# VectorE's instruction order inside a head of the first attention

## The chip, the cores and the metric

One Trainium2 chip; the same program runs on all 8 of its NeuronCores, two to each of the four sequences of 512 tokens, with no exchange between them; both cores of a pair compute the first attention for all 512 tokens. The metric is the time of one execution in device microseconds, and it is that of the slowest core. Five engines of a core run their own instruction queues in order and meet only in semaphores: TensorE (PE), VectorE (DVE), ScalarE (ACT), GpSimd (POOL) and SyncE (SP), which here issues all DMAs.

## The reference

A two-layer language-model tower on 512-wide tokens, in float32. Only the first attention is touched by the change:

```python
q = rmsnorm(hidden_states @ wq_a.T, q_norm_w) @ wq_b.T        # 16 heads, 128 + 64 (rope) wide
kv = hidden_states @ wkv_a.T                                   # 128 latent + 64 rope
q_pe = apply_rope(q_pe, cos, sin); k_pe = apply_rope(k_pe, cos, sin)
kv_dec = rmsnorm(kv_c, kv_norm_w) @ wkv_b.T                    # k_nope, v of each head
scores = jnp.einsum('bqhd,bkhd->bhqk', qf, kf) * SCALE         # causal
probs = jax.nn.softmax(scores, axis=-1)
attn = jnp.einsum('bhqk,bkhd->bqhd', probs, v)
h = h + attn.reshape(B, S, NH * D_V) @ wo.T
```

A feed-forward with 8-bit rounded weights follows (`_quant_dequant`: largest absolute value of a weight row, division by 127, rounding), then the second attention and a feed-forward with ternary weights, whose scale is the mean of the absolute weights.

## The kernel before

**Stages.** A core first makes the token table and the weight products, then runs the first attention (some 100 to 338 us of the span), the first feed-forward, the second attention and the last feed-forward. The change lies in the first attention alone, in `a_dve`, the VectorE program of that stage.

**A head.** The 512 tokens are 4 query tiles of 128; tile i sees (i + 1) x 128 keys. Each float32 product is made of three TensorE passes over a high and a low part (`split_product`): the high part is a copy by ScalarE (`..._high`), the low part is the difference, by VectorE (`..._low`). For head h the steps are: `scores` of the 4 tiles (tiles 0 and 1 together); `tile_max` (VectorE, NMX), `tile_exp` (ScalarE, PR and its sum), `tile_recip` (VectorE, RSUM), `normalise` (GpSimd, PR); `turn` (TensorE transposes), `turned_high` (PTH) and `turned_low` (PTL); `values` (the product with the latent values, in bank QB), `out_high` (OTH) and `head_out` (OTL); `project`, which adds the head's output into four banks. Meanwhile `query_latent` and `query_high`/`query_low` (QNH, QNL) make the next head's queries, and `query_rope`, `rope`, `rope_high`, `rope_low` (QPF, QPS) turn a half of the rope queries, three halves ahead: `halves_by(h)` = min(16, 3 + h). Heads 0 to 12 have one such half each, heads 13 to 15 none.

TensorE's order in head h, written out by hand: scores of tile 2, `values(h - 1)`, scores of tile 3, turn 1, latent query of h + 1, projection of h - 1 (two tiles), turn 2, rope query, projection (other two tiles), turn 3, scores of tiles 0 and 1 of h + 1. `values` waits for `turned_low(h, u, 3)`, the scores of tile 3 for the exponential of tile 1, the latent query for `head_out`.

**The work beside it.** In every head VectorE also makes passes over the feed-forward weights, `weight_dve(eng, h, j)`, j = 0 to 4: in heads 0 to 5 the row maxima of pieces (FAM, `weight_peak`, 5 a head), in head 6 the scales (`weight_scales`, at j = 0), in heads 8 to 15 the rounding of pieces that GpSimd has multiplied by their scales in the head before (W1Q and W2Q, `weight_round`, j = 0 to 2). The pieces pass through a ring FW of three buffers, which SP fills. From head 4 to head 14 ScalarE sums absolute weights (`sum_act` on WVO, three a head), the first of the three between `turned_high(h, u, 2)` and `turned_high(h, u, 3)`.

SP's queue is in order too. Behind head h on VectorE stands this piece of it:

```python
def ring_load(eng, i):
    if i >= RING:
        eng.wait_ge(fw_used, i - RING + 1)     # the piece three before is maximised or rounded
def weight_sync(eng, h):                       # run for h + 1
    for i in head_pieces(h):
        ring_load(eng, i)
    for i in head_sums(h - 1):
        sum_load(eng, i)                       # the WVO loads that sum_act of this head waits for
    ...
# then, for the next h:
    head_weights(eng, h % 2, h)                # WQ: split by GpSimd at the end of this head
```

So in a head with rounding, SP issues three ring loads (each behind one `weight_dve`), then the three loads for ScalarE's sums, then the query weights WQ of the head after the next, then rope weights WR every second head. GpSimd's order in a head is: four `normalise`, the value weights' low part (heads 0 to 6; later VectorE's, `weights_low`), three `weight_mul` (heads 7 to 15, on FW pieces and the scales SW), `split_weights` (WH, WL from WQ), `split_rope_weights` (every second head).

## Time and profile before

| | |
|---|---|
| median of 3 runs | 534.2 us (531.91 to 535.67) |
| the profiled execution | 531.6 us; span of its slowest core 529.8 us, 1.8 us lie around it |
| TensorE busy | 468.8 us (88%) |
| VectorE busy | 369.3 us (70%) |
| ScalarE busy | 256.6 us (48%) |
| GpSimd busy | 194.9 us (37%) |

Busy time is the sum over an engine's instructions, a share of the span; it says nothing yet of who waits for whom. In the rows below L1095 is `turned_low`, L1074 `rope_low`, L1081 `tile_max`, L1087 `tile_recip`, L1053 `query_low`, L828 `weight_peak`, L861 `weight_round`, L795 `sum_act`, L1172 `turned_high`. Times are us from the start of the span; a row gives the start, the duration, the engine and the line, and in brackets how long the engine was idle before it and what ended that.

### The profile page before, as it was taken

What the parts mean: (1) busy time and instruction counts of PE and PEld (TensorE: products, weight loads), DVE (VectorE), ACT (ScalarE), POOL (GpSimd) and SP (SyncE); (2) the same over time, 40 slices, a digit from 0 to 9 for tenths busy, and PEclk for the clock granted to TensorE, in tenths of its full rate; (3) what the DMA queues carried; (4) which work ended last, traced back from release to release, by engine and by line L of the source; (5) the groups of instructions that cost most, each with busy time, mean ns of one, the idle gap of its engine ahead of it and who ended that gap; (6) DMA issues with size and microseconds to landing.
All of it is one profiled execution on the core that took longest, in us unless ns stands there. A gap on an engine that the chain in (4) does not pass through costs nothing.

```text
span 529.8 us, 7908 instructions; the slowest of 8 cores (516.2 to 529.8 us)
## 1 busy us (share of the span) xinstructions
PE 468.8 (88%) x2740; PEld 341.9 (65%) x2740; DVE 369.3 (70%) x787; ACT 256.6 (48%) x582; POOL 194.9 (37%) x252
## 2 busy tenths in 40 slices
PE   3799988679999889799999999789898969999896
PEld 1345455557777677678778888545444448999473
DVE  5995422878888887888788856677576767885353
ACT  3254355244445555554655555323323578885153
POOL 0011124043442435567565664673333402330111
PEclk9989999879999999998888888878789999998999
DMA  7962584244545658366434443483000004551001
GB/s 216 274 183 57 150 244 127 76 110 114 128 110 140 164 149 217 98 172 144 117 109 148 115 136 100 169 241 116 0 0 1 1 1 159 160 163 38 0 1 40
DMA packets 36406, 62.10 MB, mean 117 GB/s; under 512 B 3984, under 2 KB 17296, under 8 KB 36112
## 3 DMA queue, kind: packets, MB, share of 16 engines
q1 hardware_dynamic: 36224, 61.35, 40.5%
q10 hardware_dynamic: 144, 0.26, 0.3%
q8 instruction: 22, 0.36, 0.3%
q14 instruction: 16, 0.13, 0.1%
HBM read 57.90 MB, written 3.70 MB: 116 GB/s over the span
## 4 chain that ended last, share of the span: by engine, by line
PE 49%; DVE 24%; ACT 11%; DMA 6%; issue 3%; POOL 3%; SPq 2%; PEldq 1%; POOLq 0%; ACTq 0%; PEld 0%; DVEq 0%
PE PS L1229 6%; PE PS L1231 5%; PE PS L1230 5%; DVE QPF L1065 4%; DVE QPS L1074 4%; PE PS L2089 4%; PE PS L624 3%; PE PS L650 3%; DVE NMX L1081 3%; DMA wqk_scr<-WQKE 3%; PE PS L1556 3%; ACT PR L1183 2%; PE PS L1755 2%; PE PS L1781 2%; PE PS L1756 2%
## 5 line engine op out<-in xcount | busy, mean ns | idle before, releaser
L1031 POOL TENSOR_SCALAR PR<-PR,RSUM 128x128 f32<-128x128 f32 (+1 forms) x64 | 35.0, 555 | 92.7 <-DVE RSUM L1087 92.5
L1183 ACT ACTIVATE PR<-PS,NMX 128x128 f32<-128x128 f32 (+1 forms) x64 | 33.5, 526 | 55.8 <-DVE NMX L1081 55.6
L856 POOL TENSOR_TENSOR FW<-FW,SW 128x704 f32<-128x704 f32 (+1 forms) x27 | 44.6, 1678 | 5.4 <-DMA SW<-scale_scr 4.8
L1229 PE MATMUL PS<-OPS,QNH 128*128 128x128 f32 (+1 forms) x64 | 26.6, 415 | 13.6 <-ACT PR L1183 9.4
L1172 ACT ACTIVATE PTH<-PS 128x256 fp32r<-128x256 f32 (+2 forms) x48 | 23.5, 490 | 27.5 <-PE PS L1288 27.5
L948 POOL TENSOR_SCALAR GW<-GW,WSC 128x1024 f32<-128x1024 f32 x16 | 18.6, 1164 | 46.6 <-DMA GW<-in_c_fc 28.3
L1095 DVE TENSOR_TENSOR PTL<-PS,PTH 128x256 fp32r<-128x256 f32 (+2 forms) x48 | 26.5, 552 | 8.6 <-ACT PTH L1172 8.1
L2089 PE MATMUL PS<-VB,PT 128*128 128x33 f32 x256 | 30.1, 273 | 0.8 <-DVE RS L1936 0.8
L2089 PEld LDWEIGHTS PS<-VB,PT 128*128 128x128 f32 x256 | 29.8, 192 | 1.3 <-issue 1.2
L1081 DVE TENSOR_REDUCE NMX<-PS 128x1 f32<-128x128 f32 (+1 forms) x64 | 29.3, 478 | 0.6 <-PE PS L1276 0.5
L1229 PE MATMUL PS<-VOH,OTH 128*128 128x512 f32 x64 | 27.1, 424 | 1.6 <-DVE OTL L1103 1.6
L1065 DVE TENSOR_TENSOR QPF<-PS,TRIG 32x256 f32<-32x256 f32 x64 | 26.9, 420 | 2.0
L795 ACT ACTIVATE WVO<-WVO 128x512 f32<-128x512 f32 x32 | 20.0, 626 | 16.4 <-DMA WVO<-in_c_projT 8.3
L609 PE MATMUL PS<-WKV,WQN 128*128 128x128 f32 x96 | 15.3, 299 | 13.9 <-DMA WOT<-in_woT 9.1
L1231 PE MATMUL PS<-VOH,OTL 128*128 128x512 f32 x64 | 26.5, 414 | 0.0
L1288 PE MATMUL PS<-CST,PR 128*128 128x128 f32 x144 | 25.5, 289 | 1.1 <-DVE PTL L1095 0.9
L1230 PE MATMUL PS<-VOL,OTH 128*128 128x512 f32 x64 | 26.4, 412 | 0.0
L1229 PE MATMUL PS<-PTH,OPS 128*128 128x256 f32 (+1 forms) x66 | 22.5, 341 | 3.6 <-DVE PTL L1095 3.6
L1087 DVE RECIPROCAL RSUM<-SUM 128x1 f32<-128x1 f32 x64 | 8.8, 156 | 23.4 <-ACT PR L1183 23.2
L624 PE MATMUL PS<-MSK,TAB 128*32 128x512 bf16 x384 | 23.8, 386 | 0.9 <-DVE MSK L497 0.9
L609 PEld LDWEIGHTS PS<-WKV,WQN 128*128 128x128 f32 x96 | 12.9, 205 | 17.4 <-DMA WOT<-in_woT 9.1
L1229 PE MATMUL PS<-OPS,WH 128*128 128x512 f32 x48 | 22.0, 457 | 2.1 <-DVE OTL L1103 2.1
(252 smaller groups left out, 1416.3 us busy)
## 6 DMA issues: line engine op xcount, KB each, us to landing
FW<-in_w_gate_up SPq DMA_DIRECT2D x22, 256.0 KB, 3.1
FW<-in_w1T SPq DMA_DIRECT2D x16, 352.0 KB, 3.4
WOT<-in_woT SPq DMA_DIRECT2D x16, 256.0 KB, 5.0
WVO<-in_c_fc SPq DMA_DIRECT2D x16, 256.0 KB, 5.3
WVO<-in_c_projT SPq DMA_DIRECT2D x16, 256.0 KB, 4.7
GW<-in_c_fc SPq DMA_DIRECT2D x8, 512.0 KB, 3.9
GW<-in_c_projT SPq DMA_DIRECT2D x8, 512.0 KB, 3.7
SW<-scale_scr SPq DMA_DIRECT2D x2, 1664.0 KB, 9.2
```

The costliest lines, as they stand in the source:

```text
L609: mm = eng.matmul(PS[:, QK_BANK, k * P:(k + 1) * P], WQN[:, u, k * P:(k + 1) * P], WKV[:, u, 0, :], start=True, stop=True)
L624: mm = eng.matmul(PS[32 * r:32 * r + 32, n % 2, :], TAB[:, part, q, :], MSK[:, q, r * S:(r + 1) * S], start=(q == 0 and part == 0), stop=( ...
L856: eng.tensor_tensor(w, w, piece_rows(i)[0], ALU.mult).then_inc(fw_mul, 1)
L1031: eng.tensor_scalar(PR[:, i, 0:(i + 1) * P], PR[:, i, 0:(i + 1) * P], RSUM[:, u, i:i + 1], 1.0, ALU.mult, ALU.mult).then_inc(pn_ready, 1)
L1065: eng.tensor_tensor(QPF[other:other + ROPE // 2, :], rope_psum(j)[r:r + ROPE // 2, :], TRIG[r:r + ROPE // 2, 1, q], ALU.mult).then_inc(qp_ ...
L1081: eng.tensor_reduce(NMX[:, u, i:i + 1], PS[:, bank, col:col + (i + 1) * P], AX, ALU.max, negate=True)\
L1095: eng.tensor_tensor(PTL[:, 0:i + 1, i * P:(i + 1) * P], PS[:, PTB, col:col + (i + 1) * P].rearrange("p (k q) -> p k q", q=P), PTH[:, 0:i + ...
L1183: eng.activation(PR[:, i, 0:(i + 1) * P], PS[:, bank, col:col + (i + 1) * P], ACT.Exp, bias=NMX[:, u, i:i + 1], accum_out=SUM[:, u, i:i + ...
L1229: eng.matmul(out, lhs[0], rhs[0], start=start, stop=False, skip_group_check=skip)
L1230: eng.matmul(out, lhs[0], rhs[1], start=False, stop=False, skip_group_check=skip)
L1231: return eng.matmul(out, lhs[1], rhs[0], start=False, stop=stop, skip_group_check=skip)
L2089: mm = eng.matmul(PS[:, 6 + m % 2, r * (HD + 1):(r + 1) * (HD + 1)], PT1[:, m % 3, r, c * P:(c + 1) * P], VB[:, c, hp, :], start=(c == 0), ...
```

## The change

VectorE's list of a head is put in another order; no instruction is added or taken away. The first pass over the weights goes from the head's start to behind the maximum of tile 3 and the rope low part; that maximum goes ahead of all passes over the weights; `rope_low` goes from the end of its head to the place behind the maximum of tile 3 of the next head; the second pass goes behind `turned_low(h, u, 1)`, the third behind `query_low` and `weights_low`.

```diff
                 if h == 0:
                     rope(2)
-                weight_dve(eng, h, 0)
                 tile_max(h, u, 2)
-                tile_recip(h, u, 0)
-                tile_recip(h, u, 1)
-                tile_recip(h, u, 2)
+                for i in range(TT - 1):
+                    tile_recip(h, u, i)
                 if h:
                     head_out(h - 1, 1 - u)
+                tile_max(h, u, 3)
+                for j in range(halves_by(h - 1), halves_by(h)) if h else (2,):
+                    rope_low(j)
+                weight_dve(eng, h, 0)
+                tile_recip(h, u, 3)
+                turned_low(h, u, 1)
                 weight_dve(eng, h, 1)
-                tile_max(h, u, 3)
-                tile_recip(h, u, 3)
-                weight_dve(eng, h, 2)
-                if h == 0:
-                    rope_low(2)
-                turned_low(h, u, 1)
                 if more:
                     query_low(h + 1, 1 - u)
                 if h >= VO_POOL:
                     weights_low(eng, h)
+                weight_dve(eng, h, 2)
                 weight_dve(eng, h, 3)
                 turned_low(h, u, 2)
                 for j in range(halves_by(h), halves_by(h + 1)):
...
                 if not more:
                     head_out(h, u, 0)
                 turned_low(h, u, 3)
-                for j in range(halves_by(h), halves_by(h + 1)):
-                    rope_low(j)
                 if more:
                     tile_max(h + 1, 1 - u, 0)
                     tile_max(h + 1, 1 - u, 1)
```

## Rows read from the trace of the kernel before

**Rows 1.** The page: its head line and the granted clock by slices.
```profile
span 529.8 us, 7908 instructions; the slowest of 8 cores (516.2 to 529.8 us)
...
PEclk9989999879999999998888888878789999998999
```

**Rows 2.** Spans and mean granted clock of two cores.
```profile
core 2: 527.0 us, clock 0.963
core 4: 529.8 us, clock 0.920
```

**Rows 3.** Busy time (count) by engine in head 10, core 4; then clock, DMA share, GB/s.
```profile
254.50:269.90 15.40, 15.05 (x80) 12.86 (x79) 12.65 (x27) 8.60 (x25) 10.53 (x11) 0.81 0.48 135
```

**Rows 4.** VectorE in time order, core 4, from head 1 into head 2.
```profile
133.67 0.87 DVE L1074 TENSOR_TENSOR QPS<-QPF,QPS 64x256 fp32r<-64x256 f32 x2
134.46 0.61 DVE L1081 TENSOR_REDUCE NMX<-PS 128x1 f32<-128x128 f32 x2
135.10 0.69 DVE L828 TENSOR_REDUCE FAM<-FW 128x1 f32<-128x512 f32 x1
...
140.21 0.16 DVE L1087 RECIPROCAL RSUM<-SUM 128x1 f32<-128x1 f32 x1 [0.85 <-ACT PR L1183]
```

**Rows 5.** TensorE in time order, core 4, head 2: where it was idle.
```profile
136.22 0.47 PE L1229 MATMUL PS<-OPS,QNH 128*128 128x512 f32 x1 [0.40 <-ACT PR L1183]
...
147.91 0.50 PE L1229 MATMUL PS<-PTH,OPS 128*128 128x512 f32 x1 [0.31 <-DVE PTL L1095]
```

**Rows 6.** VectorE in time order, core 4, heads 7 to 9 and 12 to 13.
```profile
220.99 2.74 DVE L1074 TENSOR_TENSOR QPS<-QPF,QPS 64x256 fp32r<-64x256 f32 x2 [0.20 <-ACT QPS L1164]
...
236.73 0.69 DVE L1095 TENSOR_TENSOR PTL<-PS,PTH 128x512 fp32r<-128x512 f32 x1
...
244.68 0.51 DVE L861 TENSOR_SCALAR W1Q<-FW 128x704 bf16<-128x704 f32 x1
...
245.93 0.69 DVE L1053 TENSOR_TENSOR QNL<-PS,QNH 128x512 fp32r<-128x512 f32 x1 [0.21 <-ACT QNH L1158]
...
252.75 0.69 DVE L1095 TENSOR_TENSOR PTL<-PS,PTH 128x512 fp32r<-128x512 f32 x1 [1.30 <-ACT PTH L1172]
...
297.69 0.69 DVE L1095 TENSOR_TENSOR PTL<-PS,PTH 128x512 fp32r<-128x512 f32 x1
...
305.60 0.41 DVE L861 TENSOR_SCALAR W2Q<-FW 128x512 bf16<-128x512 f32 x1
```

**Rows 7.** ScalarE in time order, core 4, end of head 9.
```profile
251.50 0.63 ACT L795 ACTIVATE WVO<-WVO 128x512 f32<-128x512 f32 x1 [3.75 <-DMA WVO<-in_c_fc]
...
252.13 0.58 ACT L1172 ACTIVATE PTH<-PS 128x512 fp32r<-128x512 f32 x1
```

**Rows 8.** SP's DMA issues in time order, core 4, head 9.
```profile
239.97 5.57 SPq L760 DMA_DIRECT2D FW<-in_w1T  x3
245.66 0.36 SPq L789 DMA_DIRECT2D WVO<-in_c_fc  x1
```

**Rows 9.** VectorE, core 4, head 14, which has no rope low part ahead of it.
```profile
311.41 0.69 DVE L1095 TENSOR_TENSOR PTL<-PS,PTH 128x512 fp32r<-128x512 f32 x1 [1.88 <-ACT PTH L1172]
...
318.55 0.41 DVE L861 TENSOR_SCALAR W2Q<-FW 128x512 bf16<-128x512 f32 x1
...
320.23 0.69 DVE L1053 TENSOR_TENSOR QNL<-PS,QNH 128x512 fp32r<-128x512 f32 x1 [0.70 <-ACT QNH L1158]
```

**Rows 10.** VectorE, core 2, the same head.
```profile
311.66 0.69 DVE L1095 TENSOR_TENSOR PTL<-PS,PTH 128x512 fp32r<-128x512 f32 x1 [4.11 <-ACT PTH L1172]
...
318.96 0.69 DVE L1053 TENSOR_TENSOR QNL<-PS,QNH 128x512 fp32r<-128x512 f32 x1 [0.22 <-ACT QNH L1158]
```

**Rows 11.** GpSimd in time order, core 4, heads 4, 7 and 9.
```profile
175.84 0.51 POOL L290 TENSOR_SCALAR WH<-WQ 128x384 fp32r<-128x384 f32 x1 [4.65 <-DMA WQ<-wqk_scr]
...
218.09 5.36 POOL L856 TENSOR_TENSOR FW<-FW,SW 128x704 f32<-128x704 f32 x3 [4.77 <-DMA SW<-scale_scr]
...
253.77 0.51 POOL L290 TENSOR_SCALAR WH<-WQ 128x384 fp32r<-128x384 f32 x1 [2.61 <-DMA WQ<-wqk_scr]
```

## Prediction

> **What bounds the kernel now.** I began with the page's head line and its row of granted clocks [rows 1], then the spans of the cores [rows 2]: the time is that of core 4, whose span of 529.8 us is 2.8 us above core 2's, and core 4 is also the one with the low clock, 0.92 in the mean. The table of busy time by head shows where: in head 10 TensorE was granted 0.81 of its full 2.4 GHz and was busy 15.05 of 15.40 us [rows 3]; the page's row shows the same from about 235 to 340 us, after 100 us at full clock with TensorE busy in most of every head. So there are two kinds of head. At full clock, TensorE in time order shows short gaps: in head 2 it waits 0.40 us for an exponential and 0.31 us for `turned_low(3)` [rows 5]. At 0.81 it hardly waits.
>
> Next I looked at what VectorE does where TensorE waits. Call the end of `turned_low(h, u, 3)` the handover: from there `values(h)` can start. Ahead of the maxima of the next head stands the rope low part, 0.87 us for its two instructions [rows 4], and behind them the first pass over the weights. That is what the change takes aside: the order on VectorE delays the exponentials, and TensorE's 0.40 us is the end of that delay. VectorE also has holes, such as the 0.85 us before a reciprocal [rows 4].
>
> Last I asked what else ends on the handover, and this decides the case. In heads 8 to 14 ScalarE waits for a DMA into WVO, for 3.75 us in head 9, does that sum, and only then the high part of tile 3: 251.50, then 252.13 to 252.71 us [rows 7]. VectorE stands idle for it (1.30 us) and the handover is at 252.75 + 0.69 = 253.44 us [rows 6]. So from the landing to the handover it is 1.94 us, all in a row. The DMA's issue at 245.66 us comes right after the third ring load, which started with the first at 239.97 and could be issued at 245.54 at the latest [rows 8], that is when VectorE's third rounding of the head had ended, 244.68 + 0.51 = 245.19 us [rows 6]. From there to the landing it took 251.50 - 245.19 = 6.31 us. Thus in head 9: third rounding, 6.31 us of DMA (a ring piece, then the sum's piece), 1.94 us, handover, with no slack. The same sum over the five heads 9 to 13 of core 4 leaves a slack of 0 to 0.7 us, 0.2 in the mean.
>
> **What the change does to that chain.** The third rounding now ends, after the handover, at 245.19 - 237.42 = 7.77 us in head 9 and 306.01 - 298.38 = 7.63 us in head 13 [rows 6]; the mean over the five is 7.76. After the change it stands behind `query_low` and `weights_low`. When can `query_low` end? It hangs on TensorE, which from the handover does the values, the scores of tile 3, turn 1 and the latent query. Head 14 shows that chain without a rope low part ahead of it, as every head will have it: at clock 0.81 it ends at 320.23 + 0.69 - 312.10 = 8.82 us [rows 9], at full clock at 318.96 + 0.69 - 312.35 = 7.30 us [rows 10]. Then the value weights' low part, an instruction of QNL's size, 0.69 us [rows 6], which overlaps the next by 0.1, so 0.6 us, and a rounding of 0.4 to 0.5 us [rows 6]. Third rounding: 9.9 us after the handover at 0.81, 8.35 us at full clock. All DMAs behind it on SP move too: the sum loads, WQ, WR.
>
> - Heads 9 to 13 at 0.81: 9.9 - 7.76 = 2.14 us later, less the slack of 0.2: +1.95 us a head, +9.7 us in all. At full clock: +0.6 - 0.2 = +0.4 (to -0.4 on cores where the slack is about 1 us), +2 us in all.
> - Head 14 has no rope low part to win back: third rounding before at 318.55 + 0.41 - 312.10 = 6.86 us [rows 9], after at 9.8, slack 0.8: +2.2 us (+2.4 at full clock).
> - The gain that was meant is inside these numbers: the maxima start at the handover, and the roundings' early place is what is paid for it.
>
> **Heads 0 to 3.** No sums there, so the chain is VectorE and TensorE. Off the path go 0.8 us of rope low part and 0.6 of a maximum pass ahead of tile 2's [rows 4]; TensorE's idle time in a head of 13.9 to 14.2 us is 0.6 to 0.9 us [rows 5], the most that can come. But the fourth pass needs the ring piece whose buffer the first one frees: first pass now done some 5.6 us after the handover (estimate: values 2.1, the output's high and low part 1.4, then on VectorE a maximum 0.7, the rope low part 0.8 and the pass 0.6 [rows 4]), 3.1 us to landing by the page's list of DMA issues, so 8.7 us, where VectorE would be ready for it at 8.1: a new wait of 0.6 us on an engine with about 13.2 us of work. Each of the three heads gains 0.1 to 0.7 us. Sum: -1 us (0 to -2.5).
>
> **Heads 4 to 8.** Gains: the rope low part there takes up to 2.74 us [rows 6]; in the new place, behind tile 3's maximum, GpSimd has done its first three `normalise` and waits. It moves off the path; TensorE's idle time here, some 9 us over the five heads, bounds it. Losses: in head 4 GpSimd already waits 4.65 us for WQ until 175.84 [rows 11], and WQ is issued behind the second pass, which moves from about 5 to 7.3 us after the handover: `normalise` of head 5 comes up to 3 us late. In head 6 the scales move back by 4.6 us, with WQ and WR behind them on SP: 1 to 3 us in head 7. In head 7 the first `weight_mul` waits 4.77 us for SW until 218.09 [rows 11]; SW is issued behind a sum load of head 6's end, so it moves by 1 us at most, but it holds back the next `normalise` whatever VectorE does. Sum: 0 us (-4 to +5), each side being some five heads of about 1 us.
>
> **GpSimd in heads 8 to 12.** WQ lands some 2.2 us after the first sum's piece (253.77 against 251.50 us [rows 7, 11]); with its split of 1.6 us (3.4 with the rope weights, heads 8 and 10) it just meets the next `normalise`: 0 in odd heads, +0 to +1.5 in heads 9 and 11. I take +1.
>
> **Contention by a page of the Trainium skill.** The two QPS instructions took 0.87 us in head 1 and 2.74 us in head 7 with a GpSimd multiplication beside them [rows 4, 6, 11]. "SBUF — State Buffer", section "SBUF: two separate sides", says that a VectorE instruction with two SBUF inputs and a GpSimd instruction exclude each other for the whole instruction. By that rule the change frees VectorE of several us in heads 4 to 12, and the trace agrees for these rows. It speaks for the change; it would decide if nothing else ended on the handover, and that is the first rival.
>
> **The sum.** On core 4, if 0.81 is granted from head 9 on as now: +9.7 + 2.2 - 1 + 0 + 1 = +11.9 us. A core at full clock: 2 + 2.4 - 1 + 0 + 1 = +4.4 us, from core 2's 527.0, that is 531.4, +1.6 us against the present slowest. The clock is a grant and need not fall at the same place; with heads 9 and 10 at full clock core 4 loses 3.1 us less. I take +8 us on the profiled 531.6 us (span 529.8 plus the 1.8 us around it), 539.6; the median of the runs shown lies 2.6 us above that execution, so 534.2 + 8 = **542 us**. The first feed-forward and what follows get the same work and are only shifted.
>
> **Rivals.**
> 1. *Faster.* SP's loads have more room than I give them (landing 3.3 instead of 4 to 6 us after the third rounding, as happens in single heads), and the chain stays under the handover. Then TensorE's idle time, 13.5 us over the attention on core 4 by its bracketed rows, is what there is to win; half of it: 534.2 - 7 = 527 us. For: in cores with 1 us of slack the chain binds in two heads of six. Against: in head 9, 12 and 13 of core 4 it ends on the handover to 0.02 us. It decides where landing follows the rounding by less than 3.3 us. Chance 0.14.
> 2. *Only the full-clock price.* The chain binds, but the 0.81 stretch becomes short or moves to another stage: +0 to +4, 536 us. For: six of eight cores show no such stretch in the attention. Against: cores 4 and 5 both do, for 100 us. Chance 0.3.
> 3. *More.* GpSimd's late splits (heads 5, 7, 8, 9, 11) each stop turn 1 for 1 to 3 us, on top: 542 + 8 = 550 us. Chance 0.1. It decides once WQ lands later than 15 us after the handover.
> 4. The change does nothing because VectorE is not the bound: the idle brackets ending on DVE rows [rows 5] speak against it; it falls inside rival 2.
>
> The forecast has 0.46 (539 to 547 us).
>
> **Range and chances.** A measurement of this kernel tells about 1% (5.3 us) from no change. Faster by over 1%, below 528.9: rival 1, 0.13. Slower by over 1%, above 539.5: forecast and rival 3 without a small edge, 0.54. The rest, 0.33. The range 530 to 549 leaves out most of rival 1 and half of rival 3.
>
> **What would show it.** In the changed trace: the rope low part at 0.87 us in all heads (right about contention); ScalarE's waits for WVO longer than 3 us in nearly all of heads 8 to 14 and the handover 1.95 us behind each landing; the third rounding 8.3 or 9.9 us after the handover by the clock; heads 13 and 14 some 2 us longer each, the clearest mark; GpSimd waiting for WQ and its first `normalise` of a head following without idle time. If those heads keep their 13.7 and 13.2 us, or the third rounding comes before 8 us, the step on TensorE's chain is wrong. If the waits for WVO are longer but the handover does not move, then DMA landing was not the bound. The prediction as a whole fails if the clock grant changes much, which no row of before can tell.

## The result and the profile after

The change made the kernel slower: 562.8 us (median of 4 runs, 560.14 to 569.65) against 533.1 us (529.17 to 535.67) for the kernel before beside it, a ratio of 1.055 with a 95% interval of 1.046 to 1.064. The profiled execution took 562.77 us. In some runs the cores of one die show a lower granted clock and the time is some per cent longer: the medians here are over all runs of a kernel, the ratios leave those runs out. The forecast was 542, with 549 as the upper end; the direction was as forecast, the size was not.

In the changed kernel the lines behind the edit have moved up by three: `turned_high` is L1169, `tile_exp` L1180, the products L1226 to L1228; the lines up to L1103 keep their numbers.

The page of the kernel after, to be read against [rows 1]: TensorE is busy for about as long as before (470.9 us), but for 84% of a longer span instead of 88%, and in the row of granted clocks the long stretch at 8 has become dips to 7 and 8 from about 170 us on.

```profile
span 560.9 us, 7902 instructions; the slowest of 8 cores (542.7 to 560.9 us)
...
PE 470.9 (84%) x2734; PEld 346.2 (62%) x2740; DVE 364.9 (65%) x787; ACT 254.3 (45%) x582; POOL 190.5 (34%) x252
...
PEclk9999999799998998789978899899889967699999
```

The spans of single cores of the kernel after, against [rows 2]: core 2 went from 527.0 to 554.2 us, core 4 from 529.8 to 560.9.

```profile
core 2: 554.2 us, clock 0.941
...
core 4: 560.9 us, clock 0.930
```

So the loss is on every core (19 to 37 us, 27 on core 2 and 31 on core 4), not on the two with the low clock alone. Where it lies shows in the time from one handover to the next (the end of `turned_low(h, u, 3)`), which I took from VectorE's rows of all 8 cores and averaged; us, for heads 1 to 15, then the handover of head 15 from the span's start:

| kernel | 1 | 2 | 3 | 4 | 5 | 6 | 7 | 8 | 9 | 10 | 11 | 12 | 13 | 14 | 15 | end |
|---|---|---|---|---|---|---|---|---|---|---|---|---|---|---|---|---|
| before | 13.9 | 14.2 | 13.9 | 14.3 | 15.4 | 14.0 | 14.2 | 17.3 | 15.4 | 14.7 | 15.4 | 14.3 | 13.9 | 12.0 | 11.5 | 333.1 |
| after | 14.6 | 14.0 | 14.0 | 15.8 | 16.6 | 12.9 | 14.6 | 24.2 | 18.5 | 17.9 | 18.6 | 17.2 | 16.3 | 15.9 | 11.8 | 361.7 |
| e1, passes late only | 14.4 | 13.6 | 14.6 | 15.2 | 16.5 | 13.6 | 14.3 | 22.4 | 18.0 | 18.0 | 17.1 | 16.1 | 16.6 | 16.3 | 11.5 | 357.2 |
| e2, passes early | 13.0 | 13.2 | 13.0 | 13.4 | 14.4 | 12.4 | 12.9 | 18.8 | 14.0 | 13.8 | 14.1 | 13.2 | 12.4 | 11.9 | 11.1 | 320.6 |
| e5, early from head 7 | 14.2 | 13.9 | 14.2 | 15.3 | 16.3 | 12.5 | 15.3 | 20.1 | 13.7 | 13.7 | 13.8 | 13.2 | 12.6 | 11.7 | 11.2 | 330.8 |
| e7, filler products | 14.3 | 14.1 | 14.2 | 15.9 | 16.7 | 12.9 | 14.4 | 23.4 | 18.4 | 16.3 | 16.6 | 15.8 | 15.3 | 15.4 | 10.7 | 353.2 |
| e10, third one place up | 14.2 | 14.1 | 14.0 | 15.7 | 16.4 | 12.7 | 13.7 | 20.7 | 16.5 | 16.4 | 15.9 | 15.2 | 14.5 | 14.0 | 10.8 | 344.1 |
| e11, SW first | 13.0 | 13.2 | 13.0 | 13.4 | 14.7 | 12.8 | 13.4 | 14.2 | 14.1 | 13.7 | 13.8 | 13.2 | 12.0 | 11.8 | 11.1 | 315.9 |

Of the 28.6 us that the last handover is later, 14.9 lie in heads 9 to 13, 3.9 in head 14, 6.9 in head 8, 2.7 in heads 4 and 5, 0.7 in heads 1 to 3; head 6 is 1.1 us shorter.

**Heads 9 to 14.** The waits of the kernel after, core 4, from 102 to 370 us (engine, line, what it waited for: us in total, times, longest):

```profile
POOL WH L290 <- DMA WQ<-wqk_scr: 43.4, 13, 8.1
...
PE PS L1226 <- DVE PTL L1095: 29.9, 13, 4.0
DVE PTL L1095 <- ACT PTH L1169: 28.2, 11, 6.4
...
ACT WVO L795 <- DMA WVO<-in_c_projT: 28.1, 5, 6.1
...
ACT WVO L795 <- DMA WVO<-in_c_fc: 22.9, 4, 6.2
```

Before, over the attention, ScalarE's two kinds of wait for WVO came to 8.3 and 7.8 us, and TensorE's wait for the low part of tile 3 to 3.6. They now are 51.0 and 29.9. That is the chain that the prediction named. One head of it, head 9 on core 4, in the order in which it runs. VectorE in time order, where the sum's own rows answer to [rows 6]:

```profile
245.09 0.69 DVE L1095 TENSOR_TENSOR PTL<-PS,PTH 128x512 fp32r<-128x512 f32 x1 [2.92 <-ACT PTH L1169]
...
250.65 0.69 DVE L1081 TENSOR_REDUCE NMX<-PS 128x1 f32<-128x512 f32 x1
251.37 1.07 DVE L1074 TENSOR_TENSOR QPS<-QPF,QPS 64x256 fp32r<-64x256 f32 x2
252.48 0.53 DVE L861 TENSOR_SCALAR W1Q<-FW 128x704 bf16<-128x704 f32 x1
...
253.51 0.74 DVE L861 TENSOR_SCALAR W1Q<-FW 128x704 bf16<-128x704 f32 x1
254.50 0.69 DVE L1053 TENSOR_TENSOR QNL<-PS,QNH 128x512 fp32r<-128x512 f32 x1 [0.25 <-ACT QNH L1155]
255.11 0.68 DVE L1010 TENSOR_TENSOR VOL<-WVO,VOH 128x512 fp32r<-128x512 f32 x1
255.71 0.52 DVE L861 TENSOR_SCALAR W1Q<-FW 128x704 bf16<-128x704 f32 x1
...
263.24 0.69 DVE L1095 TENSOR_TENSOR PTL<-PS,PTH 128x512 fp32r<-128x512 f32 x1 [3.28 <-ACT PTH L1169]
```

SP's issues in the same head, against [rows 8]:

```profile
253.03 3.55 SPq L760 DMA_DIRECT2D FW<-in_w1T  x3
256.70 0.36 SPq L789 DMA_DIRECT2D WVO<-in_c_fc  x1
257.16 1.11 SPq L789 DMA_DIRECT2D WVO<-in_c_projT  x2
258.32 0.51 SPq L278 DMA_DIRECT2D WQ<-wqk_scr  x1
```

And ScalarE at the head's end, against [rows 7]:

```profile
262.00 0.63 ACT L795 ACTIVATE WVO<-WVO 128x512 f32<-128x512 f32 x1 [5.92 <-DMA WVO<-in_c_fc]
...
262.63 0.58 ACT L1169 ACTIVATE PTH<-PS 128x512 fp32r<-128x512 f32 x1
```

The reader is to follow the times: handover 245.78; third rounding ends 256.23, that is 10.45 us after it (7.77 before); the sum's load follows it on SP at 256.70 and lands at 262.00, 5.77 us behind the rounding; the next handover is at 263.93, 1.93 us behind the landing. Over heads 9 to 13 of all 8 cores (40 heads) I took the same three terms, the period being their sum:

| kernel | third rounding after the handover | from there to the landing | landing to handover | period | `query_low` ends |
|---|---|---|---|---|---|
| before | 7.79 | 4.43 | 2.50 | 14.72 | 9.18 |
| after | 10.36 | 5.41 | 1.93 | 17.70 | 9.30 |
| e1, passes late only | 10.78 | 4.45 | 1.93 | 17.16 | 8.96 |
| e2, passes early | 6.65 | 4.49 | 2.37 | 13.51 | 7.94 |
| e7, filler products | 9.45 | 5.10 | 1.93 | 16.48 | 8.24 |
| e10, third one place up | 8.09 | 5.68 | 1.93 | 15.70 | 8.73 |

1.93 is the shortest way from the landing to the handover (sum, high part, low part). The mean stands on it after the change: in each of these heads, on each core, nothing but this chain ends on the handover, with no slack.

**TensorE's clock.** TensorE in time order, core 4, at the start of the same head, with one product of head 12's start behind it:

```profile
245.84 0.80 PE L1226 MATMUL PS<-PTH,OPS 128*128 128x512 f32 x1 [3.18 <-DVE PTL L1095]
...
299.44 0.50 PE L1226 MATMUL PS<-PTH,OPS 128*128 128x512 f32 x1 [3.19 <-DVE PTL L1095]
```

and the stretches behind those two waits (us; busy time and count of PE, PEld, DVE, ACT, POOL; then the granted clock, DMA share, GB/s):

```profile
245.80:247.00 1.20, 1.16 (x3) 0.97 (x4) 0.97 (x3) 1.10 (x3) 0.00 (x0) 0.50 0.50 158
247.00:249.00 2.00, 2.00 (x10) 1.91 (x8) 0.49 (x3) 1.71 (x8) 1.75 (x3) 0.53 0.05 14
249.00:251.00 2.00, 1.61 (x10) 1.08 (x8) 0.99 (x2) 0.60 (x1) 1.92 (x4) 1.00 0.00 0
...
299.40:300.60 1.20, 1.16 (x4) 0.97 (x5) 0.98 (x3) 1.18 (x5) 0.00 (x0) 0.79 0.05 8
300.60:302.60 2.00, 2.00 (x10) 2.00 (x10) 0.49 (x3) 1.52 (x8) 1.69 (x3) 0.50 0.00 0
```

Behind a wait of 3.2 us the granted clock stood at 0.50, the level of 1.2 GHz, for some 3 us of `values` and the scores of tile 3, which lie on the way to the latent query and so to `query_low` and the third rounding. At 299.40 the fall came a little after the work had begun again. "TensorE: Matmul & The Clock Gate" in the Trainium skill, Part 1, says that TensorE is let down to half its clock after idling and gets the full clock back with sustained work; the trace agrees for these two heads. Over all 8 cores and heads 9 to 14, 40 of the 48 waits (1.74 to 5.95 us long) had the clock at 0.50 in the second stretch of 1.5 us behind them. Behind the other eight (1.52 to 3.24 us), such as that of 3.24 us before 263.99 on core 4, it stayed at 1.00, so the fall doesn't follow every such wait. Between the handovers of heads 0 and 15 each core stood at 0.50 for 25 to 48 us, against 0 to 7 us before. The 0.81 of before (some 100 us of this stage on cores 4 and 5) was granted on no core here.

**Head 8 and heads 4 and 5.** GpSimd in time order, core 4 ([rows 11] of before), and the product that waits for it:

```profile
176.54 0.52 POOL L290 TENSOR_SCALAR WH<-WQ 128x384 fp32r<-128x384 f32 x1 [8.12 <-DMA WQ<-wqk_scr]
...
222.83 5.00 POOL L856 TENSOR_TENSOR FW<-FW,SW 128x704 f32<-128x704 f32 x3 [10.00 <-DMA SW<-scale_scr]
...
229.59 0.64 POOL L1031 TENSOR_SCALAR PR<-PR,RSUM 128x128 f32<-128x128 f32 x1
```

```profile
230.73 0.47 PE L1282 MATMUL PS<-CST,PR 128*128 128x128 f32 x1 [4.84 <-POOL PR L1031]
```

The scales' load came 4.7 us later than before (222.83 against 218.09; by the table, 2.1 us had been lost on the mean core by the handover of head 6), and behind the three multiplications and the split of WQ GpSimd's first `normalise` of head 8 (229.59) came too late: TensorE stood idle for 4.84 us in turn 1. In head 4 the split of the query weights waited 8.12 us instead of 4.65.

**What the change did gain** can be read too. VectorE's rope low part over the attention, grouped by line, kernel after (busy us, mean ns, then idle time before it); before, 29 rows came to 19.4 us, 670 ns each:

```profile
L1074 DVE TENSOR_TENSOR QPS<-QPF,QPS 64x256 fp32r<-64x256 f32 x28 | 13.8, 492 | 2.4 <-ACT QPS L1161 1.6
```

### The profile page after: what moved, and what is told of

Same layout as the page of the kernel before. It is cut to its first block, busy times and chain, and to the rows that moved or that the text cites. A ratio compares the mean times of both kernels' runs of the same rounds, so it can differ in the third digit from the quotient of the medians.

```text
span 560.9 us, 7902 instructions; the slowest of 8 cores (542.7 to 560.9 us)
## 1 busy us (share of the span) xinstructions
PE 470.9 (84%) x2734; PEld 346.2 (62%) x2740; DVE 364.9 (65%) x787; ACT 254.3 (45%) x582; POOL 190.5 (34%) x252
## 4 chain that ended last, share of the span: by engine, by line
PE 33%; DVE 26%; DMA 16%; ACT 10%; POOL 5%; issue 5%; SPq 2%; PEldq 1%; POOLq 0%; ACTq 0%; PEld 0%; DVEq 0%
DMA WVO<-in_c_projT 4%; PE PS L1226 3%; DMA WVO<-in_c_fc 3%; PE PS L2086 3%; PE PS L650 3%; PE PS L1228 3%; PE PS L1227 3%; PE PS L1553 3%; DMA SW<-scale_scr 3%; DVE QPF L1065 2%; PE PS L624 2%; DVE PTL L1095 2%; DVE QPS L1074 2%; DMA FW<-in_w_gate_up 2%; DVE MSK L497 2%
## 5 line engine op out<-in xcount | busy, mean ns | idle before, releaser
L856 POOL TENSOR_TENSOR FW<-FW,SW 128x704 f32<-128x704 f32 (+1 forms) x27 | 41.7, 1554 | 38.6 <-DMA FW<-in_w1T 19.1
L1226 PE MATMUL PS<-PTH,OPS 128*128 128x256 f32 (+1 forms) x66 | 24.6, 372 | 29.9 <-DVE PTL L1095 29.9
L1180 ACT ACTIVATE PR<-PS,NMX 128x128 f32<-128x128 f32 (+1 forms) x64 | 33.0, 521 | 34.8 <-DVE NMX L1081 34.7
L2086 PE MATMUL PS<-VB,PT 128*128 128x33 f32 x256 | 34.6, 294 | 2.3 <-DVE RS L1933 1.6
L2086 PEld LDWEIGHTS PS<-VB,PT 128*128 128x128 f32 x256 | 34.4, 216 | 3.2 <-issue 3.1
L1226 PEld LDWEIGHTS PS<-PTH,OPS 128*128 128x128 f32 x66 | 14.9, 225 | 32.7 <-DVE PTL L1095 31.7
L1169 ACT ACTIVATE PTH<-PS 128x256 fp32r<-128x256 f32 (+2 forms) x48 | 23.4, 488 | 24.7 <-PE PS L1285 24.6
L1226 PE MATMUL PS<-OPS,QNH 128*128 128x128 f32 (+1 forms) x64 | 26.9, 421 | 4.3 <-DVE QPS L1074 2.8
L1226 PE MATMUL PS<-VOH,OTH 128*128 128x512 f32 x64 | 25.7, 402 | 2.0 <-DVE OTL L1103 2.0
L1922 DVE TENSOR_REDUCE NM<-PS 128x2 f32<-128x1024 f32 x16 | 19.5, 1220 | 11.8 <-PE PS L2062 11.8
L624 PE MATMUL PS<-MSK,TAB 128*32 128x512 bf16 x384 | 25.2, 404 | 1.6 <-DVE MSK L497 1.6
L1228 PE MATMUL PS<-VOH,OTL 128*128 128x512 f32 x64 | 25.3, 395 | 0.0
L1227 PE MATMUL PS<-VOL,OTH 128*128 128x512 f32 x64 | 25.1, 392 | 0.0
L1228 PE MATMUL PS<-PTH,OPS 128*128 128x256 f32 (+1 forms) x66 | 24.8, 376 | 0.0
L1285 PEld LDWEIGHTS PS<-CST,PR 128*128 128x128 f32 x144 | 17.8, 143 | 10.9 <-issue 6.4
## 6 DMA issues: line engine op xcount, KB each, us to landing
SW<-scale_scr SPq DMA_DIRECT2D x2, 1664.0 KB, 10.2
```

What stands on the lines that cost most here:

```text
L624: mm = eng.matmul(PS[32 * r:32 * r + 32, n % 2, :], TAB[:, part, q, :], MSK[:, q, r * S:(r + 1) * S], start=(q == 0 and part == 0), stop=( ...
L856: eng.tensor_tensor(w, w, piece_rows(i)[0], ALU.mult).then_inc(fw_mul, 1)
L1180: eng.activation(PR[:, i, 0:(i + 1) * P], PS[:, bank, col:col + (i + 1) * P], ACT.Exp, bias=NMX[:, u, i:i + 1], accum_out=SUM[:, u, i:i + ...
L1226: eng.matmul(out, lhs[0], rhs[0], start=start, stop=False, skip_group_check=skip)
L1227: eng.matmul(out, lhs[0], rhs[1], start=False, stop=False, skip_group_check=skip)
L1228: return eng.matmul(out, lhs[1], rhs[0], start=False, stop=stop, skip_group_check=skip)
```

## The experiments

Theory A, the prediction's: late passes, the third above all, hold back SP's queue and with it the sums' load, ScalarE and the handover. Rivals: that the new order of maxima and rope low parts costs it (B), or that ScalarE or GpSimd is held by something else (C). The first four ran on one chip beside before at 535.25 us, e5 to e8 beside 534.24, e9 to e11 beside 531.77, e12 beside 531.36 (medians). A ratio is to the kernel before.

**e1: only the passes moved.** The kernel before, with its three passes at the places that they have after.

```diff
-                weight_dve(eng, h, 0)
                 tile_max(h, u, 2)
...
-                weight_dve(eng, h, 1)
                 tile_max(h, u, 3)
-                tile_recip(h, u, 3)
-                weight_dve(eng, h, 2)
                 if h == 0:
                     rope_low(2)
+                weight_dve(eng, h, 0)
+                tile_recip(h, u, 3)
                 turned_low(h, u, 1)
+                weight_dve(eng, h, 1)
...
+                weight_dve(eng, h, 2)
                 weight_dve(eng, h, 3)
```

> The kernel before, with the three passes over the weights alone moved to their places of the change; the rope low part stays at its head's end, and the maximum of tile 3 has no pass ahead of it. Theory A (late passes hold back SP's ring loads, behind them the loads into WVO and WQ, and ScalarE waits for WVO ahead of tile 3's high part): nearly the whole loss and some more, as the rope low part still stands between the handover and the maxima: 563 to 575 us; third rounding 9.5 to 11 us after the handover, TensorE idle some 2 to 3 us ahead of the values in heads 9 to 14. Theory B (the loss is the rope low part's new place, which holds back tile 3's reciprocal and all behind it on VectorE): within 8 us of before, 525 to 541 us.

Measured: 560.0 us, ratio 1.043 (1.036 to 1.051), some 3 us under the range of theory A and far from that of B. The passes alone make nearly the whole loss, with the rope low part where it was.

**e2: all but the passes.** The kernel after, with the passes back at their old places: the maximum of tile 3 behind the second pass, `rope_low` behind that maximum, the third pass before `turned_low(h, u, 1)`.

```diff
+                weight_dve(eng, h, 0)
                 tile_max(h, u, 2)
...
+                weight_dve(eng, h, 1)
                 tile_max(h, u, 3)
                 for j in range(halves_by(h - 1), halves_by(h)) if h else (2,):
                     rope_low(j)
-                weight_dve(eng, h, 0)
                 tile_recip(h, u, 3)
+                weight_dve(eng, h, 2)
                 turned_low(h, u, 1)
-                weight_dve(eng, h, 1)
...
-                weight_dve(eng, h, 2)
                 weight_dve(eng, h, 3)
```

> The changed kernel, with the three passes put back where they were before (the first at the head's start, the second ahead of tile 3's maximum, the third behind its reciprocal); the rope low part keeps its new place. Theory A: the loss goes, and the rope low part's gain is left: 522 to 532 us; third rounding 7 to 7.5 us after the handover. Theory B: the loss stays, 555 to 565 us.

Measured: 520.5 us, ratio 0.974 (0.969 to 0.979), a little better than expected. The rest of the change is a gain, so B falls. VectorE in head 9 of this kernel, core 2; then ScalarE at its end:

```profile
230.20 0.69 DVE L1095 TENSOR_TENSOR PTL<-PS,PTH 128x512 fp32r<-128x512 f32 x1
...
236.05 0.87 DVE L1074 TENSOR_TENSOR QPS<-QPF,QPS 64x256 fp32r<-64x256 f32 x2
...
237.04 0.51 DVE L861 TENSOR_SCALAR W1Q<-FW 128x704 bf16<-128x704 f32 x1
...
244.45 0.69 DVE L1095 TENSOR_TENSOR PTL<-PS,PTH 128x512 fp32r<-128x512 f32 x1
```

```profile
243.12 0.63 ACT L795 ACTIVATE WVO<-WVO 128x512 f32<-128x512 f32 x1 [3.48 <-DMA WVO<-in_c_fc]
```

The third rounding ends 6.66 us after the handover (237.55 - 230.89), a microsecond sooner than in [rows 6], because less stands ahead of it; the mean over 40 heads fell from 7.79 to 6.65. The landing follows it as before (4.49 us in the mean), so the whole chain moved up with it.

**e3: the sums' loads ahead of the ring's.** The kernel after; on SP, the loads for the next head's sums no longer stand behind its ring loads.

```diff
+            for i in head_sums(h - 1):
+                sum_load(eng, i)
             for i in head_pieces(h):
                 ring_load(eng, i)
-            for i in head_sums(h - 1):
-                sum_load(eng, i)
```

> The changed kernel, VectorE's order untouched; SP issues a head's three loads for ScalarE's sums ahead of the ring loads. Theory A: ScalarE no longer waits for WVO; what is left late are the query weights WQ, still behind the ring loads, and the scales of head 6: 532 to 548 us, and the clock of 1.2 GHz behind the handover goes from heads 9 to 14. Theory B: no change, 557 to 568 us.

Measured: 542.6 us (10 runs, 532.75 to 565.74), ratio 0.999 (0.988 to 1.010). The loss is gone with VectorE's order untouched, so it did go through SP's queue. The third rounding is still late (10.28 us behind the handover in heads 9 to 13), but the period there is 14.20 us, TensorE waits 0.1 us ahead of `values`, and the clock was 1.00 in the 6 us behind each of these handovers. The gain of e2 is not reached: the ring's loads and WQ still come late, and GpSimd waits for them. Waits of this kernel, core 4:

```profile
POOL WH L290 <- DMA WQ<-wqk_scr: 30.4, 7, 5.8
POOL FW L856 <- DMA FW<-in_w1T: 24.2, 12, 3.6
...
PE PS L1282 <- POOL PR L1031: 13.9, 6, 5.9
```

**e4: ScalarE's first sum behind the high part of tile 3.** The kernel after; the load may be late, but the high part no longer stands behind its sum.

```diff
-                for i in pieces[:1]:
-                    sum_act(eng, i)
                 turned_high(h, u, 3)
...
-                for i in pieces[1:]:
+                for i in pieces:
                     sum_act(eng, i)
```

> The changed kernel, VectorE's and SP's order untouched; ScalarE does its first sum of a head behind tile 3's high part instead of ahead of it, so that a late WVO stops ScalarE only ahead of the next head's exponentials. Theory A: the landing stops being a part of the handover, but the sums then stand ahead of the exponentials, so a part comes back there: 535 to 552 us. Theory B: no change, 557 to 568 us.

Measured: 556.8 us, ratio 1.038 (1.033 to 1.043), a miss of what was expected. The waits for WVO fell to 6.8 and 4.0 us on the slowest core, but all three sums now stand ahead of the next head's exponentials, for which TensorE waited 14.9 us in ten places; and GpSimd still waited 41.4 us for WQ, and TensorE 12.9 us for GpSimd's `normalise`. Here, freeing one waiter of a late queue handed the wait to the next.

**e5: early passes in heads 7 to 15 alone.** The kernel after, where `early = h >= MULS_AT` chooses e2's places in those heads.

```diff
+                early = h >= MULS_AT
+                if early:
+                    weight_dve(eng, h, 0)
                 tile_max(h, u, 2)
...
```

> The changed kernel with the passes at their early places in heads 7 to 15 (the roundings) and at the late places of the change in heads 0 to 6 (the maxima and the scales). Theory A, the roundings hold the ring and the sums' loads: most of the loss goes, 526 to 536 us, and heads 9 to 14 take 12 to 14 us each; what is left against early passes in all heads (520.5 us) is heads 1 to 8, some 8 us. If instead the scales of head 6 and the maxima are what costs, it stays above 548 us.

Measured: 529.6 us, ratio 1.003 (0.997 to 1.008). In heads 9 to 13 the period is 13.4 us in the mean, e2's 13.5. By the table's last column the late passes cost 361.7 - 330.8 = 30.9 us in heads 7 to 15, and those of heads 0 to 6 another 330.8 - 320.6 = 10.2 us against e2: 1 us in each of heads 1 to 3, 1.9 in heads 4 and 5, and from head 6's late scales 2.4 and 1.3 in heads 7 and 8.

**e6: the third pass alone.** The kernel before with one line moved.

```diff
                 tile_recip(h, u, 3)
-                weight_dve(eng, h, 2)
...
+                weight_dve(eng, h, 2)
                 weight_dve(eng, h, 3)
```

> The kernel before with the third pass alone moved behind the query's and the value weights' low parts; the first and second stay where they were, the rope low part too. Theory A, that the chain hangs on the third ring load and on nothing else: most of the loss of the three late passes together (560 us), 550 to 560 us. If it is the bunching of the three ring loads, or the first pieces being late for GpSimd's multiplications, that costs, 533 to 542 us.

Measured: 561.4 us, ratio 1.054 (1.044 to 1.064). It is just above the 550 to 560 us of theory A. One instruction of 0.5 us a head, moved behind two others of 0.69, costs as much as the whole change. The loss isn't in the same places: in heads 9 to 13 the third rounding ends 12.02 us behind the handover, as the rope low part still stands ahead, the landing follows 4.09 us later, and the period is 18.04 us; heads 4 and 5 together lose 0.5 us instead of 2.7.

**e7: TensorE kept busy in the wait.** The kernel after; ahead of each `values` of heads 8 to 14, before its wait for `turned_low`, ten products are written into the bank that `values` then overwrites. Their results are not used.

```diff
-                eng.wait_ge(pt_ready, h * 3 + (1 if part == 0 else 3))
                 eng.wait_ge(qp_prod, ROTATIONS * halves_by(h + 1))
+                if part is None and h > MULS_AT:
+                    for _ in range(10):
+                        eng.matmul(PS[:, QB, :], OPS[:, VH, 0:P], OPS[:, QH, :], start=True, stop=True)
+                eng.wait_ge(pt_ready, h * 3 + (1 if part == 0 else 3))
```

> The changed kernel; ahead of the values of heads 8 to 14, where TensorE waits 2.5 to 4 us for the handover, it makes ten products of 512 columns (2.3 us at full clock) into the bank of the values, which they overwrite; the results are not used. Theory A2, that a part of the loss is TensorE's clock, which the records show at 1.2 GHz for some 3 us behind each such wait, so that the next latent query and with it the third rounding come late: the clock stays at 2.4 GHz, the query's low part ends 7.3 to 7.8 us after the handover instead of 9.05, and the time falls by 6 to 10 us, to 552 to 557 us. Rival, that the clock costs nothing since the DMA sets the handover: 560 to 566 us, or more by what the products add.

Measured: 553.1 us, ratio 1.036 (1.025 to 1.046): with more work for TensorE the kernel is some 10 us faster than the changed one (1.036 against 1.055 of 534; the two intervals just touch), and its last handover comes 8.5 us sooner. The stretch 260 to 280 us on core 3, in the kernel after and then with the filler (columns as above):

```profile
260.00:280.00 20.00, 14.97 (x76) 12.68 (x76) 11.85 (x26) 8.04 (x23) 8.93 (x10) 0.83 0.40 120
```

```profile
260.00:280.00 20.00, 19.25 (x104) 15.48 (x103) 13.12 (x31) 10.38 (x29) 10.96 (x12) 1.00 0.49 150
```

`query_low` ends 8.24 us after the handover instead of 9.30 (7.3 to 7.8 was expected), and the third rounding 9.45 instead of 10.36. So the halved clock is about 1 us a head in the mean. It is 1.3 us in heads 10 to 13 (9.21 to 7.90); in head 9 `query_low` came no sooner (9.66 and 9.62), where TensorE waited 1.4 us in the mean for GpSimd's `normalise` in turn 1.

**e8: e2 with the sums' loads first in every head.**

```diff
+            for i in head_sums(h - 1):
+                sum_load(eng, i)
             for i in head_pieces(h):
                 ring_load(eng, i)
-            for i in head_sums(h - 1):
-                sum_load(eng, i)
```

> The rope low part and tile 3's maximum as in the change, all passes early as before, and SP issues the sums' loads ahead of the ring loads. ScalarE waited 18 us in all for WVO with the passes early; theory A gives a part of it back where it ended on the handover: 514 to 520 us. If the ring pieces, now behind three loads of 256 KB, come late for GpSimd's multiplications: 521 to 530 us.

Measured: 529.2 us, ratio 0.986 (0.980 to 0.993), a miss: slower than e2. Its heads 9 to 14 are as e2's or up to 0.9 us shorter, but head 5 took 19.5 us instead of 14.4 and head 8 21.6 instead of 18.8. Ahead of head 8 GpSimd waited 8.0 us for the scales in the mean of the cores, instead of 6.2; their load stands behind those of the sums. Head 5 was lost on VectorE: the third sum load waits on SP for ScalarE's second sum of the head, and the ring loads now stand behind it. On core 3 they begin at 173.69 (164.01 in e2), and VectorE waits for the first piece, 4.0 to 5.9 us on the eight cores, ahead of the maximum of tile 2:

```profile
165.19 8.45 SPq L789 DMA_DIRECT2D WVO<-in_c_fc  x3
173.69 10.29 SPq L760 DMA_DIRECT2D FW<-in_w_down  x5
...
179.56 0.89 DVE L828 TENSOR_REDUCE FAM<-FW 128x1 f32<-128x704 f32 x1 [5.91 <-DMA FW<-in_w_down]
```

**e9: the scales of head 6 early.** The kernel after, `weight_dve(eng, h, 0)` ahead of `tile_max(h, u, 2)` in head 6 alone.

```diff
+                if h == SCALE_AT:
+                    weight_dve(eng, h, 0)
                 tile_max(h, u, 2)
...
-                weight_dve(eng, h, 0)
+                if h != SCALE_AT:
+                    weight_dve(eng, h, 0)
```

> The changed kernel with the scales of head 6 alone back at the head's start. They stand ahead of the loads of WQ for head 8 and of SW, for which GpSimd waited 10 us in head 7; head 8 takes 24.2 us in the mean of the cores instead of 17.3. If the late scales are what costs there: head 8 falls to 18 to 20 us and the time by 4 to 6 us, to 557 to 559 us. If head 8 is lost in its own chain (third rounding, landing, and the clock behind the wait): head 8 stays above 22 us and the time at 560 to 565 us.

Measured: 555.3 us (5 runs, 554.12 to 583.19), a larger gain than the 4 to 6 us expected. Head 8 fell from 24.2 to 18.6 us, heads 9 to 14 stayed as they were (18.4 to 16.5), and the handover of head 15 came 7.4 us sooner. That is head 8's part of the loss.

**e10: the third pass one place up.** The kernel after, the third pass right behind the second, ahead of `query_low` and `weights_low`.

```diff
                 weight_dve(eng, h, 1)
+                weight_dve(eng, h, 2)
                 if more:
                     query_low(h + 1, 1 - u)
...
-                weight_dve(eng, h, 2)
                 weight_dve(eng, h, 3)
```

> The changed kernel with the third pass moved up by one place only, from behind the query's and the value weights' low parts to right behind the second pass. Theory A with its step on TensorE's chain (the third ring load waits for the latent query): the third rounding comes 7 to 8 us after the handover, TensorE's waits ahead of the values become short and its clock stays at 2.4 GHz: 527 to 540 us. If it is the bunching or the first rounding's lateness: 548 us or more.

Measured: 548.5 us (4 runs, 545.82 to 561.31), above the 527 to 540 of theory A and at the edge of the rival's 548 or more. Both have a part. The third rounding did come 2.3 us sooner (8.09 after the handover), but the landing followed it by 5.68 us instead of the 4.4 to 4.5 of before, e1 and e2: the second and third rounding stand back to back here, so two ring pieces and the sum's are issued close together. TensorE still waited 1.3 us in the mean ahead of `values` in heads 9 to 13 (3.2 in the kernel after). The mean period fell by 2.0 us only.

**e11: e2 with the scales' load ahead.** e2; on SP the load of the scales SW goes from behind the loads of head 7 to ahead of them.

```diff
         def weight_sync(eng, h):
+            if h == SCALE_AT + 2:
+                eng.wait_ge(fw_scr, 64)
+                eng.dma_start(SW[:, :], scale_scr[1:2].to_broadcast([P, ROWS1 + ROWS2])).then_inc(fw_rows, 16)
...
-            if h == SCALE_AT + 2:
-                eng.wait_ge(fw_scr, 64)
-                eng.dma_start(SW[:, :], scale_scr[1:2].to_broadcast([P, ROWS1 + ROWS2])).then_inc(fw_rows, 16)
```

> All passes early, the rope low part as in the change; SP issues the load of the scales SW ahead of head 7's ring loads and sum loads instead of behind them. GpSimd waited 6.8 us for SW in head 7 with the passes early, and head 8 took 18.8 us there against 14 in the next ones. If SW is what holds head 8: head 8 falls to 14 to 16 us, the time to 515 to 518 us. If the ring pieces and sums behind it come late instead: no gain, 519 to 524 us.

Measured: 516.8 us, ratio 0.971 (0.962 to 0.980), the fastest of all. SP in e2, core 2, then in e11, core 7; the DMA of the scales is issued at 200.10 behind two sum loads there and at 194.10 here:

```profile
195.42 4.62 SPq L789 DMA_DIRECT2D WVO<-in_c_fc  x2
200.10 0.42 SPq L819 DMA_DIRECT2D SW<-scale_scr  x1
```

```profile
194.10 0.32 SPq L807 DMA_DIRECT2D SW<-scale_scr  x1
194.47 1.70 SPq L760 DMA_DIRECT2D FW<-in_w1T  x3
```

In e2 GpSimd waited 6.85 us for the scales and head 8 took 18.8 us; in e11 GpSimd waits 0 us for them on core 7 and at most 1.4 us on the others, and head 8 takes 14.2.

**e12: e11 with the sums' loads first from head 9 on.** As e8's edit, under `late = h >= 10`, so that heads 5 and 8 keep their order.

```diff
+            late = h >= 10
+            if late:
+                for i in head_sums(h - 1):
+                    sum_load(eng, i)
             for i in head_pieces(h):
                 ring_load(eng, i)
-            for i in head_sums(h - 1):
-                sum_load(eng, i)
+            if not late:
+                for i in head_sums(h - 1):
+                    sum_load(eng, i)
```

> The passes early, the rope low part in its new place, SW's load first, and from head 9 on the sums' loads ahead of the ring loads, where the same order in all heads had cost 6 us in head 5 and 3 in head 8. ScalarE's remaining waits for WVO end on the handover by some 0.4 us a head in heads 9 to 14: 512 to 516 us against 516.8 without that. If the ring pieces then come late for GpSimd's multiplications: 517 to 522 us.

Measured: 517.9 us, ratio 0.976 (0.965 to 0.986), above the 512 to 516 us expected. Its interval overlaps that of e11, so no gain or loss is shown. In e11 the third rounding ends at 6.67 us and the way from the landing to the handover is 2.62 us in the mean, 0.7 over the shortest; the sums' load holds the handover in 8 of the 40 heads, all of them head 13.

## Why the prediction had the direction and missed the size

**Right.** The bound: the chain third rounding, SP's queue, the sums' load, ScalarE, handover ([rows 6 to 8]) is what the change lengthened, as e1, e3 and e6 show. Most of its marks came: waits for WVO over 3 us in all of heads 8 to 14 on all cores (56 waits; 7 of them before), handover 1.93 us behind each landing in heads 9 to 14, GpSimd waiting for WQ, heads 13 and 14 longer (by 2.4 and 3.9 us in the mean). The rope low part did get shorter in its new place (492 instead of 670 ns in the mean), though it wasn't 0.87 us for the pair in all heads (1.07 in head 9). The third rounding came at neither of its two times. The prediction said that it would fail if the clock grant changed much; it did.

**The step that failed: the third rounding at 9.9 us on a slow-clock core and 8.35 us at full clock.** The term of the sum that was mis-sized most is the third rounding's delay. The chosen +8 us lay between a core that loses 1.95 us in each of heads 9 to 13 and cores that lose 0.4. Measured over all cores it was 10.36 us and +2.98 us a head, 14.9 instead of 2 to 9.7 us. Its own parts were not wrong by the same amount. From `query_low` to the third rounding the step had 0.6 + 0.45 us, and 1.06 was measured (10.36 - 9.30). But `query_low` was put at 7.30 us for a core at full clock, by head 14 of core 2 [rows 10], where TensorE had waited 1.76 us for the low part and went on at a granted 1.00. In the kernel after it ended at 9.30. With the filler it ended at 8.24, with the passes early at 7.94. So about 1 us of the 2 is the clock at 0.50 behind a wait of some 3 us. The prediction had itself made that wait longer, and then priced what comes behind it at the clock of before. Of the rest, 8.24 against 7.30, a third is head 9 with its wait for GpSimd (e7). In heads 10 to 13 `query_low` ends at 7.90 with the filler and at 7.95 with the passes early, so the 7.30 of head 14 was some 0.6 us too little for them; these 0.6 us no run takes apart. Nor was the 8.82 us of core 4 [rows 9] the price of the clock alone: the handover was at 312.10, and TensorE, still at the scores of tile 2, began the values 0.85 us later:

```profile
312.95 0.53 PE L1229 MATMUL PS<-PTH,OPS 128*128 128x512 f32 x1
```

**Second: from the rounding to the landing.** I kept it at the old rows' value and took a slack of 0.2 us, 1 us at full clock. It went from 4.43 to 5.41 us. Over the kernels it goes with the time from the first to the third rounding: 1.63 us in e10 (landing after 5.68), 2.94 after (5.41), 3.28 in e7 (5.10), 4.65 in e1 (4.45), 4.86 before (4.43) and 5.4 in e2, e5 and e11 (4.49, 4.13, 4.07). In the kernel after the rope low part holds back the first rounding, which in e1 ends 1.3 us sooner at the same place among the other passes. So loads issued close together land later is a likely cause; within the 40 heads of the kernel after the two hardly go together (correlation 0.14), so it isn't shown. The slack was there: landing to handover fell from 2.50 to 1.93, so 0.57 us a head.

The three terms for heads 9 to 13 add up: 2.57 + 0.98 - 0.57 = 2.98 us a head.

**Third: head 8.** "Moves by 1 us at most" for the scales' load was wrong: SW came 4.7 us later on core 4, of which 2.1 (the mean of the cores) had been lost before. Its load hangs on the scales, which had moved back in head 6, and stands behind ring and sum loads on SP that had moved too; e9 undoes the first (wait for SW 5.8 us instead of 10.0, head 8 5.6 us shorter), e11 the second in e2's order (head 8 4.6 us shorter). Heads 4 to 8 together lost 8.9 us, outside the -4 to +5 that they were given, 6.9 of it in head 8.

**Fourth: heads 1 to 3 and 14.** -1 us was expected and +0.7 came; e2 shows 13.0 us a head against 13.9, so the 0.9 us that was to be won is there, and the late passes with their ring of three buffers take it all back (e5 against e2 gives 1.2, 0.7 and 1.2 us). The wait of 0.6 us for a new piece that I had set against the gain appears as 0.2 to 1.2 us on VectorE, 0.4 in the mean, and not at all before; what else takes the rest isn't shown by these runs. Head 14 lost 3.9 us where 2.2 to 2.4 was the forecast, and by the first step alone: its third rounding went from 6.25 to 10.42 us, while from there to the landing it took 3.6 us before and after.

Against the sum for a core at full clock, +4.4 us, the last handover came 28.6 us later. Of the 24.2 us between, 12.9 lie in heads 9 to 13 (11.9 with the 1 us for GpSimd counted there), 8.9 in heads 4 to 8, 1.7 in heads 1 to 3 and 1.5 in head 14.

**The rivals.** Faster (0.14) and "only the full-clock price" (0.3) were given a weight that rested on six cores being at full clock. The condition of the second did come, as no core was granted 0.81 in the attention, but its price of 0 to 4 us left out the clock of 0.50. The chance for "more" (0.1) was the case that came, but its mechanism, GpSimd's late splits, accounts for head 8 and some of heads 4 and 5, under 10 of 28.6 us. In head 8 it was the late scales ahead of the splits more than WQ (e9).

## What to carry to other kernels

Before an instruction is moved on one engine, list all that in-order queues issue behind it: the sums, the query weights and the scales stood behind the third pass's buffer, and 0.5 us of work moved back by some 4 us a head cost 5% (e6: third rounding at 12.02 us instead of 7.79). When the sum says that TensorE will wait about 3 us in each round, as here, price the work behind the wait at half clock as well, also on cores that have run at full clock so far. A reordering that mixes moves towards the critical chain and moves away from it is worth taking apart: here, by the last column of the table, one half was worth -12.5 us alone (e2), and the passes +24 us on the kernel before (e1) and +41 us on top of the other half (after against e2).

## What was not expected of the hardware

- Ten more products a head made a kernel faster by 10 us: behind 40 of 48 waits of 1.5 to 6 us the granted clock was 0.50, for some 3 us at 245.80 on core 4, in a stage in which TensorE was busy 75% of the time (14.97 of 20 us, core 3), and on core 3 it was 1.00 in the same 20 us with the waits filled.
- The same 256 KB load landed 4.43 us behind the rounding that let it go when the three roundings were spread over 4.86 us (before) and 5.68 us behind it when they stood within 1.63 us (e10).
